# Five staging buffers for the splits of q, k and the relative tiles, with the loads of pair 0 moved behind the last stores

## The chip, the cores and the metric

The kernel runs as one program on the 8 cores of one Trainium2 chip. Each core takes half of one of four images and exchanges nothing with the others. The metric is the device time in microseconds (us) of the slowest core. Engine names follow the profile: PE is TensorE's matmul, PEld its weight load, DVE VectorE, ACT ScalarE, POOL GpSimd, SP SyncE, which here only issues transfers.

## The reference

Two layers of the same form work on x (4 images of 32 x 32 tokens, 768 channels). Each normalises x by groups, multiplies by a 768 x 2304 matrix to get q, k and v of 12 heads (64 channels each), adds to the scores a bias made from q and two relative-position tables (one by row, one by column), takes the softmax, multiplies by v, projects with a 768 x 768 matrix, and adds x:

```python
scores = scale * einsum('bqc,bkc->bqk', q, k) + (rel_h[..., :, None] + rel_w[..., None, :])
out = einsum('bqk,bkc->bqc', softmax(scores), v)
x = x + out @ Wproj + bproj
```

All is fp32. In layer 0 a core computes all 1024 queries of its image, in layer 1 only its own 512; keys and values are always 1024.

## The kernel before, in words

**Precision by splits.** An fp32 operand is split into a high part (rounded to fp32r) and a low part (the rest), and a product is three matmuls (`three`, L633 to L636): high x high, high x low, low x high. Weights come in chunks of 256 columns: SP loads chunk j into one of two raw buffers (`load_chunk`, L409), ACT makes its high part (`w_high`, L932, recorded at L930), POOL its low part (`w_low`, L1355, recorded at L1357). Chunks 0 to 2 are q, 3 to 5 are k, 6 to 8 are v. The parts of chunk j lie in weight slot j % 2, so chunk 6 goes where chunk 4 was, chunk 7 where chunk 5 was.

**Stages of a layer on PE.** (1) q, six tiles of 128 channels; (2) key tile 0; (3) the bias tiles: row and column products with the tables (L787, L794), whose banks ACT and DVE copy out (DVE at L1297); (4) key tiles 1 to 5; (5) the v groups d = 0 to 5 (`token_group`), into which the first 14 tiles of the row maxima are mixed, beginning with `max_tile` (0, 0) behind group 3 (L667); (6) the passes of attention: pairs of heads, with scores (L686, L689), exponentials (ACT L946), and products with v (L699); (7) the projection.

**Staging.** The operands of the passes are too large to be kept, so each q, k and relative tile is split into a stage buffer (high and low, 1024 KB together) and stored to scratch memory, from which the passes load it again. The order of the 18 splits of a layer is `STAGED` (L72): q 0 to 5, k 0, r 0, r 1, k 1, r 2, k 2, ... r 5, k 5. DVE makes both parts of a q tile (`query_split`, L1252) and then copies the tile into column order for the bias tiles (L1266). ACT makes the high part of k and r (`key_high` L985, recorded at L989; `bias_high` L991), DVE the low part (`key_low` L1268, recorded at L1271; `bias_low` L1274, recorded at L1278). There are two stage buffers; split z uses buffer z % 2, and the engine that writes its high part first waits (`stage_free`, L334) until the stores of split z - 2 have landed. SP stores each split in `STAGED` order (`store_split`, L423): a q tile by 2 transfers, a k tile by 1, an r tile by 4.

**The orders written out by hand.** Every engine runs its instructions in program order. On ACT, for m = 2 to 5: `bias_high(m)`, `key_high(m)`, and behind an odd m `w_high(m // 2 + 5)`, which makes chunks 6 and 7. On SP, behind the store of r 1: the score codes, two waits, the operands of pair 0 (`load_qm`, `load_keys`, `load_q2`), then the remaining stores with chunks 7 and 8 between them; then, as chunks 7 and 8 are split, the keys for the maxima (`load_max_codes`, `load_km`), which take the place of the raw weight buffers. Chunk 8's high part is made behind the copy of v group 1 (L1082).

Of the kernel before, what the change touches and what calls it, by code (L numbers as in the profile page):

```python
# [5 lines left out]
F32 = mybir.dt.float32  # L6
# [12 lines left out]
CT = C // P  # L19
# [55 lines left out]

STORES = {"q": 2, "k": 1, "r": 4}

ATTN_AT = {0: 0, 2: 1, 6: 2, 7: 3}  # L80
# [45 lines left out]
def stored_after(l, z):  # L126

    return 16 * sum(STORES[what] for layer in range(l + 1) for i, (what, _) in enumerate(STAGED)
                    if i % 2 == z % 2 and (layer < l or i <= z))


def w_slot(j):
# [4 lines left out]
def after(engine, sem, value):  # L137

    if value > 0:
        engine.wait_ge(sem, value)  # L140


def two_layers(nc, x, wqkv, wproj, qk_bias, v_bias, proj_bias, by_row, by_col, code_max, code_score, member,
               result):
    with ExitStack() as ctx:
# [3 lines left out]
        def sem(name):  # L149
            return ctx.enter_context(nc.semaphore(name))  # L150
# [15 lines left out]
        def rtile(i, count=1):  # L166
            return R[:, i * S:(i + count) * S]
# [15 lines left out]
            o = W_START[slot] * S + low * CT * WC  # L183
            return R[:, o:o + CT * WC].rearrange("p (k n) -> p k n", k=CT)

        stage = [[rtile(24 + 2 * i + low) for low in range(2)] for i in range(2)]
        spare = sb("spare", [P, 2, S])
        recip = spare[:, 0, 0:HALF]
        recip_quarters = spare[:, 0, HALF:HALF + QUARTER]
# [90 lines left out]
        qh_staged = sem("qh_staged")  # L280
        hi_staged = sem("hi_staged")
        lo_staged = sem("lo_staged")
        stage_stored = [sem("stage_stored0"), sem("stage_stored1")]
        rel_done = sem("rel_done")
        rel_act = sem("rel_act")
        rel_dve = sem("rel_dve")
# [42 lines left out]

        def stage_at(what, m):  # L330
            z = STAGED.index((what, m))
            return z, [stage[z % 2][i] for i in PART[what]]

        def stage_free(engine, l, z):  # L334

            after(engine, stage_stored[z % 2], stored_after(l, z - 2) if z > 1 else stored_after(l - 1, NSTAGED - 2 + z) if l else 0)

        def bias_bank(r):
            return ps[:, REL_BANKS[r % len(REL_BANKS)], 0:2 * CT * HW]
# [63 lines left out]
        def _(sp):  # L403
# [19 lines left out]
            def store_split(l, what, m):  # L423
                z = STAGED.index((what, m))
                sp.wait_ge(lo_staged, NSTAGED * l + z + 1)
                tiles = rtile(24 + 2 * (z % 2), 2).bitcast(F32).rearrange("p (l s) -> p l s", l=2)
                done = stage_stored[z % 2]
                if what == "k":
                    sp.dma_start(k_dram[m], tiles).then_inc(done, 16)
                halves = tiles.rearrange("p l (g s) -> p l g s", g=HALVES[0])[:, :, 0:HALVES[l]].rearrange("p l g s -> p (l g) s")  # L430
                if what == "q":
                    for e in range(2):
                        to = q_dram[m, :, :, 0:HALVES[l], e, :].rearrange("c l g s -> c (l g) s")
                        sp.dma_start(to, halves[e * HD:(e + 1) * HD]).then_inc(done, 16)
                if what == "r":
                    for i in range(2):
                        for e in range(2):
                            to = r_dram[m, i, :, :, 0:HALVES[l], e, :].rearrange("k l g s -> k (l g) s")
                            sp.dma_start(to, halves[(2 * i + e) * HW:(2 * i + e + 1) * HW]).then_inc(done, 16)  # L439
# [5 lines left out]
            def load_qm(l, n):  # L445
                p, g = place_of(l, n)
                sp.dma_start(Qm[n % 2][CHANNELS, :].bitcast(F32), high_queries(l, n)).then_inc(qm_loaded[n % 2], 16)
                rows = r_dram[p, :, :, PART["r"][0], g].rearrange("i k e s -> (i k) (e s)")
                sp.dma_start(Qm[n % 2][1:P:2, :].bitcast(F32), rows).then_inc(qm_loaded[n % 2], 16)

            def load_q2(l, n):
                p, g = place_of(l, n)
                rows = q_dram[p, :, :, g].rearrange("c l e s -> (c l) (e s)")
                sp.dma_start(Q2[n % 2].bitcast(F32), rows).then_inc(q2_loaded[n % 2], 16)
# [15 lines left out]
            def load_score_codes(i):  # L470
                for e in range(2):
                    sp.dma_start(K1[i][e][1:P:2, :].bitcast(F32), score_code_dram).then_inc(score_codes[i], 16)
# [60 lines left out]
            for l in range(LAYERS):  # L533
                sp.dma_start(projb[:, :], proj_bias[l]).then_inc(projb_loaded, 16)
                if l == 0:
                    load_tables(0)
                load_chunk(l, 3)
                for m in range(CT):
                    store_split(l, "q", m)
                    if m % 2:  # L540
                        load_chunk(l, m // 2 + 4)
                store_split(l, "k", 0)
                store_split(l, "r", 0)
                store_split(l, "r", 1)


                if l == 0:
                    sp.wait_ge(codes_copied, 32)
                load_score_codes(0)
                for i in range(2):  # L550
                    sp.wait_ge(stage_stored[i], stored_after(l, STAGED.index(("r", 0)) - 1 + i))
                load_qm(l, 0)
                load_keys(0)
                load_q2(l, 0)
                store_split(l, "k", 1)
                load_chunk(l, 7)
                for m in range(2, CT):
                    store_split(l, "r", m)
                    store_split(l, "k", m)
                    if m == 3:  # L560
                        load_chunk(l, 8)

                for c, chunk in ((0, 7), (1, 8), (2, 8)):
                    sp.wait_ge(ws_ready, CHUNKS * l + chunk + 1)
                    load_max_codes(c)
                    load_km(c)
                for i in range(2):
                    sp.wait_ge(stage_stored[i], stored_after(l, NSTAGED - 2 + i))


                sp.wait_ge(v_done, (CT - 1) * l + 4)
                load_qm(l, 1)
                if l > 0:

                    sp.wait_ge(max_done, steps_before(l, 0) + STEPS // 2)
                    load_km(3)

                sp.wait_ge(v_dead, CT * l + 2)
                for i in range(2):
                    load_set_part(l, 0, i)  # L580

                sp.wait_ge(max_done, steps_before(l, 1))
                load_qm(l, 2)
                if l > 0:
                    load_km(4)

                sp.wait_ge(v_dead, CT * l + 4)
                for i in range(2):
                    load_set_part(l, 1, i)

                sp.wait_ge(v_dead, CT * (l + 1))
                load_q2(l, 1)
                load_score_codes(1)
                if l == 0:

                    sp.wait_ge(max_done, steps_before(l, 1) + STEPS // 2)
                    load_km(3)
                else:

                    sp.wait_ge(max_done, steps_before(l, 1) + STEPS // 2)  # L600
                    load_km(5)
                for n in range(PASSES[l] - 1):
                    during_pass(l, n)

                sp.wait_ge(max_done, steps_before(l, PASSES[l]))
                load_chunk(l, QKV_CHUNKS)
                load_chunk(l, QKV_CHUNKS + 1)
                if l > 0:

                    sp.wait_ge(stored, 16 * CT)  # L610
                for m in range(CT):
                    src = x.rearrange("(p m) s -> p m s", m=CT) if l == 0 else state
                    sp.dma_start(resid[:, m, 0:QUERIES[l]], src[:, m, :]).then_inc(resid_loaded[m], 16)
                    if m == 1:
                        load_chunk(l, QKV_CHUNKS + 2)
                if l == 0:
                    load_chunk(1, 0)
                    load_chunk(1, 1)

                    sp.wait_ge(an_ready, PASSES[0])  # L620
                    load_tables(1)
                for m in range(CT):
                    if l == 0 and m == CT - 1:
                        load_biases(1)
                        load_chunk(1, 2)
                    sp.wait_ge(y_evac, CT * l + m + 1)
                    dst = state[:, m, :] if l == 0 else result.rearrange("(p m) s -> p m s", m=CT)[:, m, :]
                    sp.dma_start(dst, resid[:, m, 0:QUERIES[1]]).then_inc(stored, 16)
# [299 lines left out]
        def _(act):  # L928
# [115 lines left out]
            for l in range(LAYERS):  # L1044
# [24 lines left out]
                w_high(l, 5)  # L1069
                for m in range(2, CT):  # L1070
                    bias_high(l, m)
                    key_high(l, m)
                    if m % 2:
                        w_high(l, m // 2 + 5)
                for d in range(CT):
                    if d == CT - 2:
                        spread_max(l, 0)
# [5 lines left out]
                for u in range(AHEAD):  # L1083
                    exps(l, 0, u)

                for i in range(2):
                    act.wait_ge(stage_stored[i], stored_after(l, NSTAGED - 2 + i))
                for n in range(PASSES[l]):
                    for u in range(STEPS):
                        attention_step(l, n, u)  # L1090
# [365 lines left out]
```

## Time and profile before

| | |
|---|---|
| median of the runs shown | 819.04 us |
| the profiled execution | 819.82 us; span of its slowest core (core 1) 818.0 us, 1.8 us lie around it |
| spans of the 8 cores | 803.3 to 818.0 us |
| busy on core 1 | PE 760.7 us (93%), DVE 494.1 (60%), ACT 313.8 (38%), POOL 247.5 (30%) |
| transfers on core 1 | 145.24 MB; SP's queue fills 58.2% of 16 DMA engines' span |

The profile is of core 1, the slowest, unless a row says another. Times in rows are us from the start of the span unless marked ns. Layer 0 runs to about 510 us; its stages 2 to 5 lie between 75 and 200 us, those of layer 1 between 540 and 660 us. A wait is shown behind an instruction as [idle time of the engine <- what released it]. Matmuls overlap, so one lasts longer than the distance to the next.

### The profile page before, as it was taken

How to read it: one execution, taken by the hardware profiler on the slowest of the kernel's cores; microseconds unless marked ns; L12 is line 12 of the kernel's file. 1: busy time of each engine (PE TensorE's matmuls, PEld its weight loads, DVE VectorE, ACT ScalarE, POOL GpSimd, SP SyncE). 2: the span in 40 equal slices, each digit the busy share in tenths (PEclk: the TensorE clock that was granted, in tenths of full speed). 3: DMA queues.
4: the chain of work that ended last, by engine and by line, in shares of the span. 5: the costliest groups of instructions: out<-in, count | busy, mean ns of one | idle time of the engine just before them, and what ended most of it. 6: DMA issues, size and time to landing. Idle time of an engine off the chain costs nothing.

```text
span 818.0 us, 10041 instructions; the slowest of 8 cores (803.3 to 818.0 us)
## 1 busy us (share of the span) xinstructions
PE 760.7 (93%) x3898; PEld 524.4 (64%) x3898; DVE 494.1 (60%) x469; ACT 313.8 (38%) x373; POOL 247.5 (30%) x183
## 2 busy tenths in 40 slices
PE   2899998999999999999998999989999989999888
PEld 1688887998455445445544587778899954454446
DVE  4848612126778777877774954943230667777593
ACT  1431512312444555455555510524031045545450
POOL 0214011300444444444444330230113034344430
PEclk9999999999999999999999999999999999999999
DMA  8199698838767776667655742178973595676742
GB/s 234 53 237 261 177 251 271 248 86 202 231 131 189 150 202 146 162 191 148 176 103 156 192 155 73 45 207 185 304 217 130 145 303 126 212 233 159 230 104 77
DMA packets 65823, 145.24 MB, mean 178 GB/s; under 512 B 11344, under 2 KB 31952, under 8 KB 63824
## 3 DMA queue, kind: packets, MB, share of 16 engines
q1 hardware_dynamic: 57584, 135.38, 58.2%
q0 software_dynamic: 3904, 6.97, 4.5%
q10 hardware_dynamic: 4288, 2.25, 2.6%
q8 instruction: 31, 0.51, 0.3%
q14 instruction: 16, 0.13, 0.1%
HBM read 105.47 MB, written 35.13 MB: 172 GB/s over the span
## 4 chain that ended last, share of the span: by engine, by line
PE 59%; DVE 12%; DMA 10%; issue 8%; ACT 5%; SPq 4%; POOL 2%; POOLq 0%; ACTq 0%; DVEq 0%
PE ps L634 10%; PE ps L636 10%; PE ps L635 10%; PE ps L699 8%; PE ps L667 7%; PE ps L686 5%; PE ps L689 5%; DVE nmax L1108 4%; DMA q_scratch<-R 2%; ACT R L930 2%; SPq L439 2%; DMA k_scratch<-R 2%; DVE accs L1124 2%; PE ps L720 2%; DMA r_scratch<-R 2%
## 5 line engine op out<-in xcount | busy, mean ns | idle before, releaser
L1108 DVE TENSOR_REDUCE nmax<-ps 128x1 f32<-128x1024 f32 x144 | 175.0, 1215 | 131.2 <-PE ps L667 131.2
L634 PE MATMUL ps<-R 128*128 128x512 f32 (+1 forms) x648 | 223.3, 345 | 8.8 <-POOL R L1357 4.7
L636 PE MATMUL ps<-R 128*128 128x512 f32 (+1 forms) x648 | 222.2, 343 | 0.0
L635 PE MATMUL ps<-R 128*128 128x512 f32 (+1 forms) x648 | 222.0, 343 | 0.0
L946 ACT ACTIVATE R_float<-ps 128x1024 f32<-128x1024 f32 x144 | 142.7, 1024 | 172.2 <-PE ps L689 167.5
L634 PEld LDWEIGHTS ps<-R 128*128 128x128 f32 x648 | 123.2, 190 | 30.4 <-issue 6.9
L699 PE MATMUL ps<-R_float,images 128*64 128x512 f32 x576 | 140.4, 608 | 1.7 <-ACT R_float L946 1.7
L635 PEld LDWEIGHTS ps<-R 128*128 128x128 f32 x648 | 123.3, 190 | 15.0
L636 PEld LDWEIGHTS ps<-R 128*128 128x128 f32 x648 | 123.2, 190 | 14.2
L1357 POOL TENSOR_TENSOR R<-wraw,R 128x1536 fp32r<-128x1536 f32 x17 | 62.1, 3655 | 216.4 <-ACT R L930 197.4
L667 PE MATMUL ps<-Kmax,R 128*128 128x512 f32 x288 | 99.3, 426 | 13.2 <-DVE nmax L1108 11.5
L1349 POOL TENSOR_TENSOR accs<-accs,R_float 128x1024 f32<-128x1024 f32 x36 | 87.2, 2422 | 59.8 <-ACT R_float L946 59.8
L686 PE MATMUL ps<-R 128*128 128x512 f32 x288 | 93.1, 405 | 8.1 <-DMA R<-rowf 2.9
L689 PE MATMUL ps<-R 128*128 128x512 f32 x288 | 90.7, 396 | 0.0
L667 PEld LDWEIGHTS ps<-Kmax,R 128*128 128x128 f32 x288 | 44.7, 188 | 69.8 <-DVE nmax L1108 56.8
L699 PEld LDWEIGHTS ps<-R_float,images 128*64 128x64 f32 x576 | 34.9, 136 | 71.1 <-issue 44.9
L686 PEld LDWEIGHTS ps<-R 128*128 128x128 f32 x288 | 53.3, 190 | 30.7 <-issue 16.2
L400 POOL DMA_DIRECT2D R<-r_scratch x36 | 18.7, 519 | 163.2 <-PE ps L689 163.2
L689 PEld LDWEIGHTS ps<-R 128*128 128x128 f32 x288 | 54.9, 191 | 13.0
L1127 DVE TENSOR_TENSOR accs<-accs,R_float 128x1024 f32<-128x1024 f32 x36 | 59.9, 1664 | 3.2 <-ACT R_float L946 3.2
L1271 DVE SCALAR_TENSOR_TENSOR R<-ps,qkb,R 128x1024 fp32r<-128x1024 f32 x12 | 15.4, 1284 | 59.2 <-ACT R L989 59.2
L930 ACT ACTIVATE R<-wraw 128x1536 fp32r<-128x1536 f32 x24 | 35.5, 1481 | 26.7 <-DMA wraw<-in_wqkv 22.4
(65 smaller groups left out, 599.7 us busy)
## 6 DMA issues: line engine op xcount, KB each, us to landing
wraw<-in_wqkv SPq DMA_DIRECT2D x18, 768.0 KB, 8.4
R<-r_scratch SPq DMA_DIRECT2D x54, 256.0 KB, 4.5
k_scratch<-R SPq DMA_DIRECT2D x12, 1024.0 KB, 6.6
R<-k_scratch SPq DMA_DIRECT2D x24, 512.0 KB, 7.4
R<-q_scratch SPq DMA_DIRECT2D x18, 512.0 KB, 7.3
R<-q_scratch SPq DMA_DIRECT2D x32, 256.0 KB, 5.8
q_scratch<-R SPq DMA_DIRECT2D x12, 512.0 KB, 8.3
r_scratch<-R SPq DMA_DIRECT2D x24, 256.0 KB, 4.3
```

The costliest lines, as they stand in the source:

```text
L634: pe.matmul(out, a[0], b[0], start=first, stop=False)
L635: pe.matmul(out, a[0], b[1], start=False, stop=False)
L636: return pe.matmul(out, a[1], b[0], start=False, stop=last)
L667: last = pe.matmul(dst[:, ks], Qm[n % 2][:, j * P:(j + 1) * P], Km(c)[:, ks], start=True, stop=True)
L686: pe.matmul(D(u % 2)[:, cols], K1[p % 2][e][:, ks], ring[:, SET * i + u % SET, cols], start=True, stop=False)
L689: last = pe.matmul(D(u % 2)[:, cols], K2[p % 2][e][:, ks], Q2[i][:, cols], start=False, stop=True)
L699: done = pe.matmul(ps[own[e], 6, :], v_head(2 * place_of(l, n)[0] + e)[:, u, :], probs[u][:, e * HALF:(e + 1) * HALF], start=u == 0, stop= ...
L946: act.activation(probs[u], D(u % 2), ACT.Exp, scale=SCALE).then_inc(probs_ready, 1)
L1108: dve.tensor_reduce(nmax[:, n % 2, j:j + 1], D(1) if spare and j % 2 else D(2), AX_X, ALU.max, negate=True).then_inc(max_taken, 1)
L1127: dve.tensor_tensor(acc, acc, probs[u], ALU.add).then_inc(added, 1)
L1349: pool.tensor_tensor(acc_even, acc_even, probs[u], ALU.add).then_inc(added_even, 1)
L1357: pool.tensor_tensor(wsplit(w_slot(j), 1), wraw[:, j % 2, :, :], wsplit(w_slot(j), 0), ALU.subtract).then_inc(ws_ready, 1)
```

## The change

Five stage buffers in place of two. The three new ones are tiles 18 to 23 of the big array, which are also the place of pair 0's operands in the passes (`Qm[0]`, `Q2[0]`, `K1[0]`, `K2[0]`). Split z now uses buffer z % 5 and waits for the stores of split z - 5. Since pair 0's operands share the place with the stage buffers, SP loads them only when the last stores of all five buffers have landed. On ACT, `w_high` for chunks 6 and 7 stands ahead of `key_high(m)`, with a wait of its own that the key tiles which use the same weight slot are done. The waits ahead of the passes count five semaphores in place of two.

```diff
+STAGES = 5
 def stored_after(l, z):
-                    if i % 2 == z % 2 and (layer < l or i <= z))
+                    if i % STAGES == z % STAGES and (layer < l or i <= z))
+def last_of_stage(i):
+    return max(z for z in range(NSTAGED) if z % STAGES == i)
...
-        stage = [[rtile(24 + 2 * i + low) for low in range(2)] for i in range(2)]
+        stage = [[rtile(first + low) for low in range(2)] for first in (24, 26, 18, 20, 22)]
...
         def stage_free(engine, l, z):
-            after(engine, stage_stored[z % 2], stored_after(l, z - 2) if z > 1 else stored_after(l - 1, NSTAGED - 2 + z) if l else 0)
+            i = z % STAGES
+            if z >= STAGES:
+                engine.wait_ge(stage_stored[i], stored_after(l, z - STAGES))
+            elif l > 0:
+                engine.wait_ge(stage_stored[i], stored_after(l - 1, last_of_stage(i)))
...
# SP, behind the store of r 1
-                load_score_codes(0)
-                for i in range(2):
-                    sp.wait_ge(stage_stored[i], stored_after(l, STAGED.index(("r", 0)) - 1 + i))
-                load_qm(l, 0)
-                load_keys(0)
-                load_q2(l, 0)
                 store_split(l, "k", 1)
                 load_chunk(l, 7)
...
# SP, behind the store of k 5
+                for i in range(STAGES):
+                    sp.wait_ge(stage_stored[i], stored_after(l, last_of_stage(i)))
+                load_qm(l, 0)
                 for c, chunk in ((0, 7), (1, 8), (2, 8)):
                     sp.wait_ge(ws_ready, CHUNKS * l + chunk + 1)
                     load_max_codes(c)
                     load_km(c)
-                for i in range(2):
-                    sp.wait_ge(stage_stored[i], stored_after(l, NSTAGED - 2 + i))
+                load_q2(l, 0)
+                load_score_codes(0)
+                load_keys(0)
...
# ACT, m = 2 to 5
                     bias_high(l, m)
+                    if m % 2:
+                        act.wait_ge(mt_done, 2 * CT * l + CT + m + 1)
+                        w_high(l, m // 2 + 5)
                     key_high(l, m)
-                    if m % 2:
-                        w_high(l, m // 2 + 5)
...
# ACT, ahead of the passes
-                for i in range(2):
-                    act.wait_ge(stage_stored[i], stored_after(l, NSTAGED - 2 + i))
+                for i in range(STAGES):
+                    act.wait_ge(stage_stored[i], stored_after(l, last_of_stage(i)))
```

## Rows read from the trace of the kernel before

**Rows 1.** Spans of the cores, with the granted TensorE clock.
```profile
core 1: 818.0 us, clock 0.991
core 2: 813.3 us, clock 0.994
core 5: 803.3 us, clock 1.000
```

**Rows 2.** Timeline of PE: start, us, engine, line, what [idle before <- releaser].
```profile
93.85 0.50 PE L634 MATMUL ps<-R 128*128 128x512 f32 x1
...
137.91 0.53 PE L634 MATMUL ps<-R 128*128 128x256 f32 x1 [2.97 <-POOL R L1357]
...
158.65 0.38 PE L634 MATMUL ps<-R 128*128 128x256 f32 x1 [1.71 <-POOL R L1357]
...
550.93 0.49 PE L787 MATMUL ps<-images,accs 128*64 128x192 f32 x1 [2.59 <-DVE images L1266]
...
558.31 0.35 PE L787 MATMUL ps<-images,accs 128*64 128x192 f32 x1 [1.55 <-DVE attn L1297]
```

**Rows 3.** Busy time by stretch: five engines, granted clock, DMA share, GB/s.
```profile
135.00:145.00 10.00, 7.09 (x46) 7.09 (x47) 1.40 (x2) 2.17 (x2) 2.85 (x1) 0.83 0.94 239
550.00:555.00 5.00, 4.07 (x44) 4.10 (x46) 0.78 (x3) 0.00 (x0) 0.00 (x0) 0.66 1.10 170
```

**Rows 4.** Timeline of ACT and POOL in layer 0's key tiles.
```profile
124.70 1.12 ACT L989 ACTIVATE R<-ps,qkb 128x1024 fp32r<-128x1024 f32 x1 [16.01 <-DMA k_scratch<-R]
...
132.87 1.48 ACT L930 ACTIVATE R<-wraw 128x1536 fp32r<-128x1536 f32 x1
...
155.13 3.47 POOL L1357 TENSOR_TENSOR R<-wraw,R 128x1536 fp32r<-128x1536 f32 x1 [17.27 <-ACT R L930]
```

**Rows 5.** Timeline of ACT and DVE around layer 1's bias tiles.
```profile
540.22 0.69 ACT L1056 ACTIVATE images<-ps,qkb 128x512 f32<-128x512 f32 x1 [3.39 <-PE ps L636]
...
546.10 1.97 DVE L1260 CAST R<-images 128x512 fp32r<-128x512 f32 x1 [4.74 <-DMA q_scratch<-R]
...
549.14 0.41 DVE L1260 CAST R<-images 128x512 fp32r<-128x512 f32 x1
...
555.13 1.11 ACT L989 ACTIVATE R<-ps,qkb 128x1024 fp32r<-128x1024 f32 x1 [10.93 <-DMA q_scratch<-R]
```

**Rows 6.** Transfers by place: KB each, median us from issue to landing.
```profile
k_scratch<-R SPq DMA_DIRECT2D x12, 1024.0 KB, 6.6
Kmax<-k_scratch SPq DMA_DIRECT2D x24, 256.0 KB, 6.1
```

**Rows 7.** Busy time by stretch in layer 0, key tiles and v groups.
```profile
95.00:160.00 65.00, 60.33 (x332) 52.91 (x331) 14.93 (x11) 18.88 (x17) 10.93 (x4) 0.97 0.85 244
160.00:170.00 10.00, 10.00 (x85) 10.00 (x85) 0.00 (x0) 1.02 (x1) 2.96 (x1) 1.00 0.89 188
```

**Rows 8.** Timeline of PE in layer 1: v groups 0 and 2, first maximum.
```profile
600.73 0.28 PE L634 MATMUL ps<-R 128*128 128x256 f32 x1
...
618.00 0.28 PE L634 MATMUL ps<-R 128*128 128x256 f32 x1
...
633.85 0.63 PE L667 MATMUL ps<-Kmax,R 128*128 128x512 f32 x2
```

**Rows 9.** Timeline of SP's queue in layer 1: the last maxima's keys.
```profile
625.96 0.58 SPq L459 DMA_DIRECT2D Kmax<-k_scratch  x1
```

**Rows 10.** Timeline of PE in layer 0: the first scores.
```profile
199.57 0.62 PE L686 MATMUL ps<-R 128*128 128x512 f32 x2
```

**Rows 11.** Core 2, busy time by stretch, columns as in rows 3.
```profile
130.00:165.00 35.00, 31.41 (x225) 29.93 (x224) 7.08 (x6) 11.52 (x10) 10.38 (x3) 0.95 0.86 236
540.00:560.00 20.00, 17.34 (x148) 14.75 (x147) 10.35 (x19) 5.59 (x11) 1.60 (x1) 1.00 0.83 230
```

**Rows 12.** Core 5, the same.
```profile
130.00:165.00 35.00, 32.79 (x255) 31.58 (x254) 5.81 (x5) 10.91 (x10) 10.47 (x3) 1.00 0.87 244
540.00:560.00 20.00, 17.44 (x149) 15.10 (x149) 9.46 (x16) 8.79 (x14) 0.58 (x1) 1.00 0.85 229
```

More of the change, by code:

```diff
@@ L282, in two_layers @@
         lo_staged = sem("lo_staged")
-        stage_stored = [sem("stage_stored0"), sem("stage_stored1")]
+        stage_stored = [sem("stage_stored%d" % i) for i in range(STAGES)]
         rel_done = sem("rel_done")
@@ L331, in stage_at @@
             z = STAGED.index((what, m))
-            return z, [stage[z % 2][i] for i in PART[what]]
+            return z, [stage[z % STAGES][i] for i in PART[what]]
         def stage_free(engine, l, z):
-            after(engine, stage_stored[z % 2], stored_after(l, z - 2) if z > 1 else stored_after(l - 1, NSTAGED - 2 + z) if l else 0)
+            i = z % STAGES
[3 more added lines that the diff above has]
+                engine.wait_ge(stage_stored[i], stored_after(l - 1, last_of_stage(i)))
         def bias_bank(r):
@@ L425, in store_split @@
                 sp.wait_ge(lo_staged, NSTAGED * l + z + 1)
-                tiles = rtile(24 + 2 * (z % 2), 2).bitcast(F32).rearrange("p (l s) -> p l s", l=2)
-                done = stage_stored[z % 2]
+                tiles = rtile((24, 26, 18, 20, 22)[z % STAGES], 2).bitcast(F32).rearrange("p (l s) -> p l s", l=2)
+                done = stage_stored[z % STAGES]
                 if what == "k":
```

## The prediction

> **What bounds the kernel now.** I began with the spans of the cores: core 1 is the slowest at 818.0 us, core 5 the fastest at 803.3 [rows 1]. All run the same instructions, so 15 us of the slowest core's time are waits that other cores do not have. On core 1 PE is busy for 93% of the span, so the second view is PE's own timeline, read for idle time alone. Between the start of layer 0 and its passes, and again in layer 1, four waits stand out, all next to the staging [rows 2]: 2.97 and 1.71 us for POOL's weight split (chunks 6 and 7, ahead of v groups 0 and 2), 2.59 us for DVE's last column copy of q, 1.55 us for DVE's copy of a bias bank. Together they are 8.82 us.
>
> The third view is the clock. Full speed is 2.4 GHz. Right behind the 2.97 us wait the mean granted clock of a 10 us stretch is 0.83, behind the 2.59 us wait that of a 5 us stretch is 0.66 [rows 3]: each time a short piece at 1.2 GHz, after PE had stood still. The losses are 0.17 x 10 = 1.7 us and 0.34 x 5 = 1.7 us. So staging costs core 1 8.82 + 3.4 = 12.2 us.
>
> The fourth view is what the late engines themselves waited for. In layer 0, ACT makes the high part of chunk 6 only at 132.87, because it stands behind `key_high(2)` and `key_high(3)`; the first of them sat idle for 16.01 us until the store of k 1 had landed and freed its buffer [rows 4]. In layer 1, DVE's cast of q 4 waited 4.74 us, and `key_high(0)` 10.93 us, both for a q store [rows 5]. All four waits of PE thus go back to the same thing: with two buffers a split cannot start before the store two places ahead has landed, and a 1024 KB store takes 6.6 us [rows 6].
>
> **Layer 0, the waits for weights.** Key tiles 1 to 5 run without a break from 93.85 to 134.94 (137.91 less its wait of 2.97) [rows 2], 8.2 us each. Key tile 3 is done at 118.5. Then come chunk 6's high part, 1.48 us, and POOL's low part, 3.47 [rows 4]: ready at 123.5, 11.4 us ahead of need. For this ACT must have passed r 3 and k 2, which now wait for the stores of r 0 and k 0, issued before key tile 1 is done. Chunk 7 follows key tile 5: 134.94 + 4.95 = 139.9. It is needed two v groups later; two groups take 618.00 - 600.73 = 17.3 us [rows 8], so at 152.2. Both waits and the 1.7 us of low clock go: 2.97 + 1.71 + 1.7 = 6.4 us. The new wait on ACT asks for key tile m, which `key_high(m)` right behind it needs anyway. What the copy delays is `key_high`, its low part and its store, by 1.48 us twice; the next reader of those banks is a v group at least 8 us later.
>
> **Layer 1, the waits for q.** PE would finish key tile 0 at 550.93 - 2.59 = 548.34 [rows 2]. The last q tile leaves PSUM at 540.22 + 0.69 = 540.9; DVE needs 550.93 - 549.14 = 1.8 us for a split with its copies [rows 2, 5], so 542.7. Three splits of the six can be held up by POOL's weight splits: the same cast took 1.97 us beside one and 0.41 without [rows 5]. At the most the last one waits a whole 3.47 us [rows 4], 546.2, still 2.1 us early. `key_high(0)` started at 555.13, 4.2 us behind the first bias tile; now it starts with it, more than the 1.55 us that PE lost behind it. So 2.59 + 1.55 + 1.7 = 5.8 us go.
>
> **The loads of pair 0.** On SP 9 transfers (2 score codes, 2 for `Qm`, 4 keys, 1 for `Q2`) move from behind r 1 to behind k 5, past the stores of k 1 to k 5 and r 2 to r 5 and chunks 7 and 8. At 0.58 us an issue [rows 9] SP is 5.2 us earlier with the stores, and later has 5.2 us more in a place where it waits for chunk 8 anyway. Who waits is PE, at the first maximum, which needs `Qm`, the max codes and three keys, and then at the first scores. I price it from when the last store lands. By work: key tile 5 is done at 134.94, then 1.48 for chunk 7 and about 2.4 for the two parts (1.12 [rows 4] and the DVE half of the same size), issue at 138.8, landed 6.6 later [rows 6], 145.4. By bytes: from 95 on there are 11 stores of 1024 KB and two chunks of 768 KB, 13.1 MB; at the 244 GB/s that this stretch had [rows 7] they take 54 us, to 149. The lowest rate that I found while the DMA engines were over 85% busy is 188 GB/s [rows 7], 70 us, to 165. I take 149, since 244 is the mean over this very stage. Chunk 8 is split about 6.2 us behind v group 1 (625.96 less three issues of 0.58 = 624.2, against 618.00) [rows 8, 9], so at 158.4; four issues later the last key lands 1.7 + 6.1 us on [rows 6, 9], at 166.2. The first maximum comes 15.85 us behind group 1 [rows 8], at 168.0. It fits by 1.8 us, and in layer 1 the same sequence ran before with no wait of PE at the maximum [rows 8]. At 188 GB/s there are seven issues and the landing to come after 165, 175.2: 7 us late. Scores are due at 199.57 - 6.4 = 193 [rows 10], over 20 us behind the last key. Ends for this term: 0 and 7 us; I take 0.
>
> The Trainium skill, "DMA: Bandwidth & Descriptors", Specifications, states about 358 GB/s of HBM per core. By that the 13.1 MB would take some 37 us (an estimate from the page), the stores would never be late and the 7 us end would be void. The trace does not agree: 244 GB/s at a busy share of 0.85 [rows 7]. The sum goes by the rows.
>
> The rest (five semaphores for two, a few more waits in SP's and ACT's streams that are already met) I cost at nothing: ACT's stand ahead of passes that begin 40 us after the last store.
>
> **Sum.** 818.0 - 6.4 - 5.8 = 805.8 on core 1. Core 2 lost 3.59 + 2.66 us of PE and 0.05 x 35 = 1.7 of clock [rows 11] and comes to 805.3, so the slowest stays near 806. With the 1.8 us around the span 807.6; the profiled execution stood 0.8 above the median, so I say **807**.
>
> **Rivals.** *A, the DMA engines set the pace* (0.13). More buffers move no more bytes per second. For it: the share was 0.85 to 0.94 in the stage [rows 3, 7]. Against: 3 MB of loads leave the stage, and chunk 6 now hangs only on stores of 20 us earlier. At 188 GB/s the first maximum of layer 0 is 7 us late: 814.6. The skill's same page, Rules for kernel authors, says that transfers from all queues run on the same 16 DMA engines; by that rule this rival is the case to expect once the splits run ahead.
>
> *B, layer 1's wait is VectorE's own* (0.08). If POOL's splits hold DVE more often than counted, 2.59 + 1.55 + 1.7 stay: 813.4. For it: the cast of 1.97 us [rows 5]. The skill's "SBUF — State Buffer", SBUF: two separate sides, states that GpSimd and such a VectorE operation lock the port pair for a whole instruction; the trace's two casts agree.
>
> *C, slower: pair 0's operands come too late* (0.05). It decides once the first maximum of layer 0 waits more than 12.2 us, that is once the last store lands behind 170, 13.1 MB at under 175 GB/s. At 160 the stores end at 177, the wait is 19 us and the time 818.0 - 12.2 + 19.3 + 1.8 = 827. Against: no stretch of the stage was that slow.
>
> *D, more goes than core 1 shows* (0.18). Core 5 lost only 2.21 + 2.56 us at these places [rows 12], so without them it would run 798.5. If core 1's and core 2's other waits, outside the change, fall away as they did on core 5, the time is 800 to 804.
>
> *E, nothing happens* (0.03), the waits have another cause: 819.
>
> **Numbers.** The forecast, 805 to 810, has 0.53. The range 801 to 815 takes in A, B and most of D, and leaves out C, E and the low end of D, about 0.15. Two per cent, about what a measurement of this kernel tells from no change, is 802.7 and 835.4. Faster by more: most of D and a little of the forecast, 0.18. Slower by more: the tail of C, 0.03. Within: 0.79.
>
> **What would show it.** PE's timeline without idle time ahead of v groups 0 and 2 and at the first bias tile; no stretch below full clock around 140 and 552; ACT's high part of chunk 6 near 118.5 and no ACT wait for stores over 6 us among the key tiles; the last k store issued near 139 and pair 0's loads landed by 172. PE idle at the first maximum would speak for A or C; POOL beside a long DVE cast just ahead of the first bias tile for B. The prediction is wrong if the four waits are gone and the slowest core is still above 811, for then something else took the time.

## The result, and the profile after

The changed kernel takes **810.18 us** (median of 6 runs, 808.65 to 813.25). Its time over that of the kernel before is 0.9885, with a 95% interval of 0.9856 to 0.9914, about 9.4 us less. Executions in which one die ran slower than the other are left out of this and every ratio below. The forecast was 807 in a range of 801 to 815, and "within 2%". The time is in the range and under 2%, but the gain is real: its interval lies clear of no change. Timed a second time, the same kernel gave 807.8 and a ratio of 0.9834 [0.9759, 0.9908].

The spans of the cores come first, as in [rows 1]. The profiled execution took 809.91 us.

```profile
core 1: 799.7 us, clock 1.000
core 2: 808.1 us, clock 0.995
...
core 5: 805.8 us, clock 0.996
```

Core 1, the slowest before, is 18.3 us shorter. Core 2 is now the slowest and is only 5.2 us shorter. The mean over the eight cores fell by 8.2 us, from 810.6 to 802.5.

Next come the stretches of the staging on core 2, with the columns of rows 3. The first is the stretch of [rows 11].

```profile
130.00:165.00 35.00, 35.00 (x272) 34.06 (x272) 2.21 (x2) 6.94 (x6) 7.02 (x2) 1.00 0.62 190
535.00:560.00 25.00, 25.00 (x183) 21.27 (x182) 10.05 (x16) 10.46 (x15) 5.05 (x2) 1.00 0.97 264
```

PE is busy from end to end of both, at full clock. In layer 0 the same 35 us held 31.41 us of PE at a clock of 0.95 before [rows 11]. PE's timelines give the length of each stage on every core. From the start of layer 0's key tile 1 to its first maximum they now show 74.0 us on each, where it was 76.8 to 80.8. From the first matmul of layer 1's normalisation to its first bias tile, with all q tiles and key tile 0 between ("q tiles" below), it is 39.2 to 39.3 us (40.3 to 41.9 before), and the bias tiles take 5.4 (5.9 to 11.9). The stages were thus not only shortened but made equal.

The timelines of ACT, POOL, SP and PE on core 2 in layer 0 show the steps of the forecast in order of time (chunk 6 twice, then the tail of the stores, then the first maximum).

```profile
119.14 1.49 ACT L940 ACTIVATE R<-wraw 128x1536 fp32r<-128x1536 f32 x1 [6.04 <-PE ps L646]
...
120.53 1.10 ACT L999 ACTIVATE R<-ps,qkb 128x1024 fp32r<-128x1024 f32 x1
...
120.70 3.52 POOL L1369 TENSOR_TENSOR R<-wraw,R 128x1536 fp32r<-128x1536 f32 x1 [11.74 <-ACT R L940]
...
139.29 0.33 SPq L441 DMA_DIRECT2D k_scratch<-R  x1
144.47 0.49 SPq L459 DMA_DIRECT2D R<-q_scratch  x1
...
160.78 0.59 SPq L471 DMA_DIRECT2D Kmax<-k_scratch  x1
...
168.37 0.63 PE L677 MATMUL ps<-Kmax,R 128*128 128x512 f32 x2
```

ACT makes chunk 6's high part at 119.14, as soon as key tile 3 is done: its idle time ends on PE, no longer on a store. On core 1 of before, at 132.87, it had been 13.7 us later [rows 4]. SP's `Qm` load at 144.47 stands behind the waits for all five buffers, so every store had landed by then. The last maxima's keys go out at 160.78, and PE starts the first maximum with no idle time ahead of it.

In layer 1 (DVE, POOL and ACT of core 2) the splits now run to the end of the q tiles.

```profile
527.82 3.66 POOL L1369 TENSOR_TENSOR R<-wraw,R 128x1536 fp32r<-128x1536 f32 x1 [4.04 <-ACT R L940]
528.17 3.86 DVE L1274 TENSOR_TENSOR R<-images,R 128x512 fp32r<-128x512 f32 x1
...
532.85 0.69 DVE L1274 TENSOR_TENSOR R<-images,R 128x512 fp32r<-128x512 f32 x1
...
535.63 0.60 DVE L1278 COPY images<-images 128x256 f32<-128x256 f32 x2
...
542.06 1.11 ACT L999 ACTIVATE R<-ps,qkb 128x1024 fp32r<-128x1024 f32 x1 [2.90 <-PE ps L646]
```

DVE's last copy of q ends at 536.2, and PE needs it at 541.9, when key tile 0 is done. `key_high(0)`, which waited 10.93 us for a q store [rows 5], starts with the end of key tile 0.

**What took time instead** stands far behind the staging, at the end of layer 0's passes. PE of core 2, first in its timeline and then, with the columns of rows 3, in the stretch around that row:

```profile
430.94 0.70 PE L696 MATMUL ps<-R 128*128 128x512 f32 x2 [3.24 <-DMA R<-rowf]
...
428.00:436.00 8.00, 5.07 (x16) 2.47 (x16) 3.25 (x2) 2.31 (x3) 2.30 (x2) 0.79 0.81 259
```

Ahead of the last pass PE waits 3.24 us for the row of maxima, which goes through `rowf` and back out to the partitions. Behind it the mean granted clock is 0.79 over 8 us, which costs another 1.7 us (0.21 x 8). The transfers of core 2 from 415 to 440, with the columns of rows 6, show what travels beside the row:

```profile
wraw<-in_wproj SPq DMA_DIRECT2D x2, 768.0 KB, 10.5
images<-in_x SPq DMA_DIRECT2D x2, 512.0 KB, 12.8
...
R<-rowf ACTq DMA_DIRECT2D x2, 4.0 KB, 5.8
R<-rowf POOLq DMA_DIRECT2D x2, 4.0 KB, 8.3
```

The row's pieces of 4 KB land 5.8 to 8.3 us behind their issue (medians; 5.5 to 6.0 on this core before), beside 2.5 MB of weights and x. Whether these loads make the row late is tested below.

Before, the same scores on core 2 had waited 0.47 us, and the 8 us around them were at full clock. On the eight cores in order this wait was 0.33, 2.85, 0.47, 0.50, 0.71, 0.85, 0 and 0 us before, and is 2.09, 1.64, 3.24, 2.19, 0.55, 3.78, 2.52 and 0.54 now. (It is named after the row, which the profile gives as the releaser on most of the cores; for cores 0 and 3 of before and 1, 3, 4 and 7 of now it gives none.) Layer 0's passes, from the first product with v to the last pass's row sums, went from 252.7 to 257.1 us on core 2. Staging gave core 2 back 5.6 us in layer 0 and 1.6 + 1.3 in layer 1, 8.5 in all; the passes of layer 0 took about 4.5 of it.

### The profile page after: what moved, and what is told of

Read it like the earlier page. It is cut to its first block, busy times and chain, and to the rows that moved or that the text cites. A ratio compares the mean times of both kernels' runs of the same rounds, so it can differ in the third digit from the quotient of the medians.

```text
span 808.1 us, 10047 instructions; the slowest of 8 cores (796.9 to 808.1 us)
## 1 busy us (share of the span) xinstructions
PE 756.6 (94%) x3898; PEld 521.4 (65%) x3898; DVE 496.0 (61%) x469; ACT 313.6 (39%) x373; POOL 247.5 (31%) x183
## 3 DMA queue, kind: packets, MB, share of 16 engines
q10 hardware_dynamic: 4288, 2.25, 2.4%
## 4 chain that ended last, share of the span: by engine, by line
PE 71%; DVE 9%; issue 7%; DMA 7%; ACT 3%; POOL 1%; SPq 1%; POOLq 0%; ACTq 0%; DVEq 0%
PE ps L644 14%; PE ps L646 14%; PE ps L645 14%; PE ps L709 8%; PE ps L677 7%; PE ps L696 5%; PE ps L699 5%; DVE nmax L1120 4%; DMA R<-k_scratch 2%; DMA R<-r_scratch 2%; PE ps L730 2%; PE ps L797 2%; ACT R L940 2%; ACT R_float L956 1%; DVE accs L1136 1%
```

## The experiments

My theory after the result: two buffers cause the waits of layer 1, all three parts of the change together those of layer 0, and the new wait for the row is lateness of a small transfer behind bulk loads. The rivals: one part does it all; the row is late because of chance alone.

**order_only**: the kernel before, with only ACT's order changed.

```diff
-                    key_high(l, m)
                     if m % 2:
+                        act.wait_ge(mt_done, 2 * CT * l + CT + m + 1)
                         w_high(l, m // 2 + 5)
+                    key_high(l, m)
```

> Two buffers and the early loads of pair 0 as before; only ACT's copies of chunks 6 and 7 stand ahead of the key tile's high part. Theory (late stores hold ACT, the order matters little): chunk 6 moves from 132.9 to about 130.6 us on a core like core 1 of before, so PE's first wait falls from 3.0 to about 0.6 us, but the second one grows by what the first gave back, to 3 us or more, since ACT reaches r 5 as late as before. Layer 1's waits of 2.6 and 1.6 us stay. Time within 2 us of before. Rival (the order of the copies alone removes the weight waits): both waits of layer 0 are gone, 6 us less.

Measured: 0.9954 [0.9933, 0.9974]. Chunk 6's wait is gone on every core. Chunk 7's, 0.8 to 2.2 us, is left on four cores. Layer 0's stage takes 74.0 to 76.5 us. Layer 1 has its waits still. The result lies between the two expectations: the first wait goes whole, as the rival had it, and the second stays on half of the cores, though it does not grow to 3 us. The rows of the slowest core, 7: PE's waits of layer 0's stage (engine, line, what it waited for, total, count, longest), ACT in that stage, then PE's waits from 535 to 560.

```profile
PE ps L634 <- POOL R L1359: 2.2, 1, 2.2
...
123.74 1.12 ACT L989 ACTIVATE R<-ps,qkb 128x1024 fp32r<-128x1024 f32 x1 [15.20 <-DMA k_scratch<-R]
...
129.24 1.48 ACT L930 ACTIVATE R<-wraw 128x1536 fp32r<-128x1536 f32 x1
149.32 1.47 ACT L930 ACTIVATE R<-wraw 128x1536 fp32r<-128x1536 f32 x1
...
PE ps L787 <- DVE attn L1299: 4.5, 1, 4.5
```

ACT still idles 15.20 us for the store of k 1, but chunk 6 no longer stands behind two of these, and at 129.24 it is in time. The order alone removes most of layer 0's loss, though the stores stay late.

**defer_only**: the kernel before, with only pair 0's loads moved.

```diff
                 store_split(l, "r", 1)
-                load_score_codes(0)
-                for i in range(2): sp.wait_ge(stage_stored[i], ...)
-                load_qm(l, 0); load_keys(0); load_q2(l, 0)
                 store_split(l, "k", 1)
...
+                # behind the last stores, as in the changed kernel
```

> Two buffers and ACT's old order as before; only the 9 loads of pair 0 move behind the last stores. Theory 1 (two buffers are the limit, as the prediction has it): the waits of layer 0 shrink little, at least 4 of the 6.4 us stay, and layer 1's stay; time within 3 us of before. Theory 2 (the 3 MB of loads among the stores made the stores late): key_high(2) no longer waits 16 us, chunk 6 is copied by 125 us, both waits of layer 0 go, 6 us, while layer 1's waits at the bias tiles, which come from the q stores ahead of any of these loads, stay at 2 to 4 us; time about 6 us below before.

Measured: 0.9947 [0.9925, 0.997]. Layer 0's stage takes 74.0 us on all eight cores, with two buffers and the old order. Layer 1 is as before (q tiles 40.0 to 42.2, bias tiles 6.5 to 10.8). Core 1, the slowest: its two stretches, ACT in layer 0, SP, DVE in layer 1, and PE's waits from 535 to 560.

```profile
130.00:165.00 35.00, 35.00 (x275) 34.19 (x274) 5.02 (x4) 9.42 (x9) 7.01 (x2) 1.00 0.76 212
535.00:560.00 25.00, 19.86 (x146) 16.78 (x145) 11.54 (x19) 6.14 (x12) 3.50 (x1) 0.86 0.78 204
...
110.83 1.12 ACT L987 ACTIVATE R<-ps,qkb 128x1024 fp32r<-128x1024 f32 x1 [2.55 <-DMA k_scratch<-R]
122.05 1.48 ACT L928 ACTIVATE R<-wraw 128x1536 fp32r<-128x1536 f32 x1
...
106.08 0.33 SPq L429 DMA_DIRECT2D k_scratch<-R  x1
...
537.19 2.33 DVE L1258 CAST R<-images 128x512 fp32r<-128x512 f32 x1 [2.88 <-DMA q_scratch<-R]
...
PE ps L785 <- DVE attn L1295: 3.8, 1, 3.8
```

This is the experiment that corrects the prediction's cause; it came out in the main as theory 2 had it, though with 4.3 us less, not 6. The 16.01 us for which `key_high(2)` waited [rows 4] are 2.55 us here, with the same two buffers. The store of k 1 goes out at 106.08. In the kernel before SP issued it only at 111.82, behind the nine loads of pair 0 and their wait (SP of core 1, the first and last of these loads and the store):

```profile
104.38 2.29 SPq L472 DMA_DIRECT2D R<-score_code_scratch  x2
...
111.02 0.76 SPq L454 DMA_DIRECT2D R<-q_scratch  x1
111.82 0.67 SPq L429 DMA_DIRECT2D k_scratch<-R  x1
```

There it was under way beside those 3 MB until it landed at 124.7. So it lost time both in SP's queue and on the way; the run takes both away and does not tell them apart. The Trainium skill, "DMA: Bandwidth & Descriptors", Rules for kernel authors, has it that transfers of all queues share one set of DMA engines; the late landing fits that, and the rule spoke for this part of the change, where I had used it as an argument against the whole.

**stages_only**: the changed kernel with ACT's old order (the diff of order_only undone).

> The changed kernel with ACT's old order: chunks 6 and 7 behind the key tile's high part. Theory (buffers and moved loads do the work): chunk 6 is copied near 119.5 in place of 119.1 us, chunk 7 near 136.5; PE has none of the four waits, key tiles with v groups take 74.0 us as in the changed kernel, time within 1 us of it. Rival (the early copy is needed): waits of 1 to 3 us ahead of v groups 0 or 2 on most cores, 3 to 6 us slower than the changed kernel.

Measured: 0.9842 [0.9751, 0.9932]. Every stage is as short as in the changed kernel, on all eight cores. This run and defer_only differ in the number of buffers alone: with two, PE of every core waits for DVE ahead of and among layer 1's bias tiles, 2.4 to 5.1 us in all; with five, no core has such a wait of 0.1 us or more. So two buffers are shown to be the cause of layer 1's waits. Core 1, the two stretches and chunk 6's high part:

```profile
130.00:165.00 35.00, 35.00 (x277) 34.30 (x276) 1.28 (x1) 6.93 (x6) 7.01 (x2) 1.00 0.58 185
535.00:560.00 25.00, 25.00 (x183) 21.24 (x182) 10.33 (x13) 10.46 (x15) 6.54 (x2) 1.00 1.01 265
...
119.03 1.48 ACT L940 ACTIVATE R<-wraw 128x1536 fp32r<-128x1536 f32 x1
```

The early copy of the weights adds nothing once the buffers and the loads are right: chunk 6 is split at 119.03 in the old order (core 1) and at 119.14 in the new (core 2).

**stages3**: the changed kernel with three buffers.

```diff
-STAGES = 5
+STAGES = 3
...
-... for first in (24, 26, 18, 20, 22)]
+... for first in (24, 26, 18)]
```

> The changed kernel with three stage buffers in place of five. Theory (layer 1's waits come from the q stores, each within two splits of the next use): q splits come every 4.1 us in layer 1 and a q store takes 5 to 7 us from the split to landing, so three buffers give 12 us and are nearly enough: q 39.2 to 40, bias tiles 5.4 to 6.5 us, layer 0's key tiles and v groups 74.0 on all cores, time within 2 us of the changed kernel. Rival (the depth of five is needed): layer 1's waits stay as with two buffers, 2 to 5 us at the bias tiles, time 812 to 815.

Measured: 0.9918 [0.9889, 0.9947]. Layer 0's stage is 74.0 us on all cores. Layer 1's q tiles take 39.3 to 41.8 and its bias tiles 5.4 to 7.1. Core 3: DVE's casts in layer 1 and PE's wait at the first bias tile.

```profile
531.44 0.43 DVE L1272 CAST R<-images 128x512 fp32r<-128x512 f32 x1 [5.45 <-DMA q_scratch<-R]
540.77 0.43 DVE L1272 CAST R<-images 128x512 fp32r<-128x512 f32 x1 [5.94 <-DMA q_scratch<-R]
...
PE ps L797 <- DVE images L1278: 2.6, 1, 2.6
```

In layer 1 the q splits still catch up with their stores: a third buffer shortens the waits but does not end them on every core. On some cores they are longer than the theory allowed (q tiles up to 40 us), while the time is within its 2 us. Layer 1 is what needs five, or at least more than three; four was not run.

**after_again**: the changed kernel once more, to see whether the wait for the row is a property of the kernel or of the one profile.

> The changed kernel unchanged, for a second profile. Theory (the passes gave back about 2 us): the stages take 39.2, 5.4 and 74.0 us on all cores again, and the wait for the row near 430 us is again 0.5 to 4 us, over 1.5 us on at least five cores. Rival (that wait was chance in one profile): it is under 1 us on most cores, as before, and the slowest core comes to 805. Time about 810, or 807 by the rival.

Measured: 807.8 us. The wait for the row was 0.64, 1.80, 2.90, 0.49, 0, 2.25, 0.98 and 0.68 us on the eight cores. It exceeds 1.5 us on three cores; in the first profile it did on six, and before on one. At least five had been expected, and the time is near the rival's 807, so the size of the waits in the first profile was in part chance. The mean of layer 0's passes is 253.8 us here (253.4 before, 255.3 in the first profile). The slowest core is now core 6 with 806.9 us, which loses its time in layer 1 instead: its passes there take 131.6 us (124.5 before), 4.3 of it a wait for keys near 754. The place of the row's wait is a property of the kernel, its size on a given core is not.

**x_late**: the changed kernel; in layer 0 SP waits for the last pass's row before it issues the loads of x.

```diff
                 load_chunk(l, QKV_CHUNKS + 1)
+                if l == 0:
+                    wait_for_row(sp, l, PASSES[l] - 1)
```

> The changed kernel, but at the end of layer 0 SP waits until the rows of the last pass have landed before it loads x (6 x 512 KB). Theory (the core's own x loads run ahead of the few KB of the rows on the same DMA engines, and worst where the partner core loads x at the same time): PE's wait for the row near 430 us falls below 1.2 us on every core, layer 0's passes take at most 254 us on all (252.4 to 257.8 in the two profiles of the changed kernel), and the time is 1 to 3 us less, 805 to 808. Rival (the rows are late for another reason, or the partner's loads alone do it): the later core of a pair still waits 2 to 4 us and the time stays at 808 to 810.

Measured: 0.989 [0.9863, 0.9918], no better than the changed kernel. The wait is 0.54 to 2.51 us, more even and not gone; layer 0's passes take 252.8 to 254.6. Core 6 has the longest:

```profile
PE ps L698 <- DMA R<-rowf: 2.5, 1, 2.5
```

**tail_late**: the same wait put two lines higher, ahead of the two projection chunks as well.

```diff
+                if l == 0:
+                    wait_for_row(sp, l, PASSES[l] - 1)
                 load_chunk(l, QKV_CHUNKS)
```

> The changed kernel, but at the end of layer 0 SP waits for the rows of the last pass ahead of the two projection chunks (768 KB each) as well as of x. In x_late, with the x loads alone moved, the later core of a pair still waited 0.5 to 2.5 us for the rows. Theory (the core's own bulk loads in front of or beside the rows make them late, the chunks too): the wait near 430 us falls below 1 us on all cores, whatever the distance between partners, and layer 0's passes take 252 to 253.5 us. Rival (it is the partner's traffic, or the ring's parts, which are still there): the later core of pairs less than 2 us apart still waits 1.5 us or more. Time 805 to 808 by the theory, since layer 1's last wait decides, 808 to 810 by the rival; 1 to 3 us worse where the chunks are now late for ACT's copies.

Measured: 806.5 and 808.4 us, too few for an interval. The wait for the row is gone on all eight cores (0.63 us on cores 0 and 4 is for a part of the ring). The transfers of core 2 from 415 to 440 again:

```profile
wraw<-in_wproj SPq DMA_DIRECT2D x2, 768.0 KB, 7.1
...
R<-rowf ACTq DMA_DIRECT2D x2, 4.0 KB, 2.8
R<-rowf POOLq DMA_DIRECT2D x2, 4.0 KB, 2.3
```

But a few microseconds later there is another, here on core 1 in the view of waits from 432 to 440, to be read from the last row up:

```profile
DVE attn L1166 <- DMA spare<-spare: 5.9, 1, 5.9
ACT spare L942 <- DVE attn L1166: 5.7, 1, 5.7
PE ps L711 <- ACT spare L942: 2.6, 1, 2.6
```

With the bulk loads behind the row, its pieces land in 2.3 to 2.8 us on core 2, and it is in time on every core. That SP's chunk and x loads together make it late is therefore shown. PE then waits for the next small transfer, the broadcast of the reciprocals, for up to 2.6 us. This broadcast was slow in the changed kernel too, where the wait for the row brought PE to it later: from its first issue to its last landing it takes 9.3 to 11.7 us here and 8.7 to 10.1 there. Whether the bulk loads slow it is not shown, since no run moved them behind it as well. The wait is moved, not removed: the passes take 252.4 to 255.5 us, about what they did.

**keys_first**, **both** and **tail_late_keys** look for a faster kernel. They load the next pair's keys ahead of the ring's parts in layer 1; `both` adds the edit of x_late, `tail_late_keys` that of tail_late.

```diff
                     load_q2(l, n + 1)
+                    if l == 1 and p + 1 < PAIRS:
+                        load_keys(p + 1)
                     for i in range(2):
                         load_set_part(l, n + 1, i)
-                if g == 0 and p + 1 < PAIRS:
+                if g == 0 and p + 1 < PAIRS and (l == 0 or n == 0):
                     load_keys(p + 1)
```

> The changed kernel, but in layer 1 SP loads the next pair's keys ahead of the ring's parts, which wait for ACT's copies. Theory (the wait of 1.5 to 4.4 us near 750 us on all cores, ahead of the last pass, is for keys that were issued late): it falls below 1 us, the clock stays up behind it, layer 1's passes take 119 to 121 us on all cores in place of 122 to 132, and the time is 4 to 7 us less, 801 to 805. Rival (the queue is simply full, and the ring's parts behind the keys are late in their place): the wait moves to the ring's parts and the time stays within 2 us of the changed kernel.

> x_late and keys_first together. If both theories hold, the gains add: no wait over 1.2 us near 430 and 750 us, all cores between 793 and 799 us, time 797 to 802. If only one holds, it gives that one's time; if both rivals hold, 808 to 810.

> tail_late with the keys of layer 1 ahead of the ring's parts (keys_first). If both hold, no wait over 1.2 us near 430 us, waits near 750 us as in keys_first (0 to 2.5 us), slowest core 795 to 798, time 797 to 800, 1 to 3 us under x_late with keys_first. By the rival of tail_late the time equals that one's, 800 to 803.

Measured: 0.9831 [0.979, 0.9872], 0.9811 [0.977, 0.9852] and 0.9765 [0.9695, 0.9834]. All three are faster than the kernel before. Against the changed kernel they were not timed side by side; their runs (803.8 and 804.1, 800.5 to 802.8, 800.3 to 803.0 us) are below all of its own, 806.9 to 813.3. The reason is the second late transfer, in layer 1 near 750 us. On the slowest core of the second profile of the changed kernel PE waits there for keys (first row); with the keys ahead of the ring's parts the slowest core waits less, and for the row (second row, keys_first, core 7):

```profile
PE ps L696 <- DMA R<-k_scratch: 4.3, 1, 4.3
```

```profile
PE ps L698 <- DMA R<-rowf: 1.0, 1, 1.0
```

Layer 1's passes take 120.6 to 124.0 us in the three versions, where the changed kernel's two profiles have 122.1 to 131.6. The wait for keys stood in the kernel before too (1.9 to 5.0 us on seven cores), so the change did not bring it in. The intervals of the three versions overlap, and `both` and `tail_late_keys` ran in the same time, so which of them is best is open; what tail_late adds is not shown.

## Why the prediction was right and where it was wrong

**The four waits.** They are gone on every core, as forecast, with the low clock behind them. Core 1's stages gave 6.7 us in layer 0 (6.4 said) and 6.1 in layer 1 (5.8 said). Chunk 6 was split at 119.14 (118.5 said), the last k store issued at 139.29 (near 139).

**The loads of pair 0.** Right in that nothing waits for them, and by about the margin given: key landing about 167 (160.78 plus six), first maximum at 168.37. The price by bytes was too high: I took 149 us for the last landing, and the stores had landed by 144.47, a little ahead of the 145.4 by work. Rival A fell by this, and C with it.

**Rival B.** POOL's split did hold DVE: the same operation took 3.86 us beside it and 0.69 alone. The Trainium skill, "SBUF — State Buffer", SBUF: two separate sides, tells of a port pair which the two engines share and which one of them locks for a whole instruction; the two rows agree. It did not decide, since DVE was done 5.7 us ahead of need.

**The cause: wrong.** "All four waits of PE thus go back to the same thing: with two buffers a split cannot start before the store two places ahead has landed." The sentence holds for layer 1's two, which went with the number of buffers alone (defer_only against stages_only). Layer 0's two went with the loads of pair 0 alone, at two buffers, on all cores, and most of their loss with ACT's order alone. I had read that the store of k 1 landed late [rows 4], and did not ask why it was late; SP's queue, one view further, has the nine loads ahead of it. Whether more buffers would have hidden these waits with the loads left early is open, since the new buffers take the loads' place. The sum did not suffer, and that was luck: the change did both.

**The size: wrong.** The term of the sum that failed is the one of zero for all that lies outside the staging: "so the slowest stays near 806". Take the stage savings alone from each core's span before, and the slowest is core 1 at 805.2 (core 2 at 804.8), which is the forecast. The profile has 808.1 on core 2: its passes in layer 0 grew by about 4.5 us, of which the longer wait for the row is 2.8 and the low clock 1.7. On core 1 the passes shrank, by 2.6 and 2.0 us. Over the eight cores layer 0's passes went from 253.4 to 255.3 us. In the second profile that mean is 253.8, and the term fails elsewhere: core 6, not among the slow ones before, is the slowest with 7.2 us more in layer 1's passes. So the 807.8 us of that timing come close to the forecast without bearing out the zero. Rival D had the sign of this wrong: other waits did not fall away as on core 5, they moved to other cores, core 5 among them (3.78 us). It was an error to take a wait that one core shows (core 1, 2.85 us for the row) for something that this core keeps. The range holds the time all the same, but its upper part was there for A and B, which did not come.

**The chance.** "Two per cent, about what a measurement of this kernel tells from no change" was too coarse: six runs gave an interval of 0.3% to either side, so a gain of 1.1% shows. By my own sum of 12 us, 1.5%, the likeliest case was one that a measurement tells from nothing.

## What to carry to other kernels

Follow a late store back one step more than to the buffer it holds: ask what its queue issued ahead of it and what shared the DMA engines with it, for moving that may do what more buffers are meant to do. When the waits of the slowest core are summed, do not count the other stages as fixed: a small transfer beside bulk loads that is late on one core in the profile of before can be late on other cores afterwards, and its whole wait belongs in the range. And moving the bulk loads behind one small transfer only helps if no other small transfer follows.

## What the runs showed of the hardware

**Aligned neighbours.** I had not expected cores to matter to one another here. I set the wait for the row beside the distance in time between cores 0 and 1, 2 and 3, 4 and 5, 6 and 7, measured at the start of the products with v; 32 pairs from the eight profiles whose kernels leave the end of layer 0's passes as it was (before, changed twice, order_only, defer_only, stages_only, stages3, keys_first).

| distance of the two cores | wait of the later core for the row |
|---|---|
| up to 1.7 us | 1.25 to 3.93 us, mean about 2.6 |
| 1.8 to 3.4 us | 0.98 to 2.25 us |
| 3.8 us and more | 0 to 0.71 us |

Before, the cores were 0.9, 4.6, 4.5 and 4.1 us apart, and only core 1 waited long. The earlier core of a pair mostly waits less than 1 us, in a few cases up to 2.6. The change took away the unequal waits of the staging, in its first profile all cores start this product within 1.7 us, and the wait is long on six of them. With the bulk loads behind the row (tail_late) the distance no longer matters. The Trainium skill, "HBM Reference", Specifications (TRN2), states that the two cores of a domain share its bandwidth. If the pairs here are such domains, a pair's bulk loads would meet when the cores are level. The runs fit this but show only that distance and wait go together: that the neighbour's loads are the cause is not shown, since no run shifted one core against the other on purpose.

**A gain that evens out the cores may cost.** The removal of waits shortened the cores' stages by 6 to 16 us and made the cores level at the start of layer 0's passes. In the first profile up to 4.5 us came back there on some cores; that the levelness is the reason is, as said, not shown. What remains after tail_late_keys, spans of 795.3 to 801.2 us, is a wait of up to 2.4 us for the reciprocals near 435 and of up to 1.9 for the row near 750.
